# A new order of the work on four engines in an eight-core layer norm, attention and FFN kernel

## The chip, the cores and the metric

The kernel runs on all 8 cores of one Trainium2 chip. Each core makes 256 of the 2048 output rows. The time is that of the slowest core, in device microseconds (us). The engines of a core are TensorE (PE; PEld is its weight load), VectorE (DVE), ScalarE (ACT) and GpSimd (POOL). SyncE (SP) and the queues of ScalarE and GpSimd issue transfers. Every engine runs its own instructions in the order in which the program writes them; semaphores tie the engines together.

## The reference

Input x is (1, 2048, 512) float32. The FFN's weights are small integers with a scale per output and group of 128 inputs.

```python
xn = _layernorm(x, axis=-1)
# attention, d = 128, one head
qkv = jnp.einsum('bsc,cf->bsf', xn, Wqkv) + bqkv
attn = jax.nn.softmax(jnp.einsum('bqd,bkd->bqk', q, k) * scale, axis=-1)
s = jnp.einsum('bqd,dc->bqc', jnp.einsum('bqk,bkd->bqd', attn, v), Wo) + bo
# FFN, inner width 1792
gate_score = jax.nn.silu(jnp.einsum('bsh,ih->bsi', xn, Wg))
intermediate = gate_score * jnp.einsum('bsh,ih->bsi', xn, Wu)
g = _silu(jnp.einsum('bsi,hi->bsh', intermediate, Wd))
x = x + s * g
```

## The kernel before

**Tiling.** A core takes all 2048 rows of x, its own 256 first, in 16 tiles of 128 rows. They come in five groups, `GROUPS` = tiles 0-1, 2-3, 4-7, 8-11, 12-15, one transfer each from SyncE's queue, while ScalarE's queue loads wqkv and the scales. Every tile is normalised (GpSimd, or ScalarE for tiles 1, 3, 6, 10, 14), transposed by TensorE (`transpose_xn`) and split into a high float16 half (`xn_hi`, ScalarE) and the rest (`xn_lo`, VectorE), since float32 values are multiplied as three products of float16 halves (`SPLITS`). K and V are projected for all 16 tiles, Q for the own two. The same split is made of weights, q, k, v, the probabilities and h.

**Scales ahead of the projections.** The weights are brought into float16's range by powers of two that come from maxima: VectorE takes the maximum of wqkv and of the scale columns (`absmax`, L842 to L846), TensorE turns them (`turn_absmax`), VectorE takes the row maximum, TensorE spreads it (`spread_absmax`), and VectorE makes `fit` (L858 to L836). The high halves of the weights, and so every projection, wait for `fit_ready`.

**Attention.** The row maximum comes from a product of the high halves alone (`max_scores`, `reduce_scores`). Then `scores`, `subtract_maximum`, two exponentials (ScalarE), the low half (VectorE) and `weighted_values` run for eight pairs of key tiles (kp 0 to 7). `normalise_o`, `transpose_o`, `o_hi`, `split_o` and `attention_out` finish it.

**FFN.** Its work is a fixed list of items in pairs, `FFN_ITEMS`: for each of 14 inner tiles a gate (g) and an up (u) product for each of four input groups (pair = g and u of one group), and for each inner tile four products of the down projection (y, at = output block 0 to 3). Pairs 0 to 15 are the gate and up products of tiles 0 to 3, 16 to 19 y of tiles 0 and 1, 20 to 27 the gate and up products of tiles 4 and 5, and from 28 on two pairs of gate and up are followed by one of y; pair 33 is the second half of y of tile 2, pair 42 the first half of y of tile 4. Each product of an input group has its own scale, so every item is taken out of PSUM apart: by a scaled copy on ScalarE (`drain`), some of it into `y_part`, or by a scaled accumulation on VectorE (`accumulate`, L802). GpSimd adds what ScalarE left in `y_part` (`add_gate_up`, L415; `add_y`, L401, for tiles 2 to 11) and makes the low half of h (`h_lo`, L407). h = silu(g) * u is made for two tiles at a time (`silu(u)`, `make_h(u)`, `h_hi(u)`, `h_lo(u)`; u is tile / 2), and y of tiles 2u and 2u+1 needs `h_lo(u)`. PSUM banks are a ring of five for the main part of the FFN: a pair waits until the pair five before it is drained.

**What sets the order.** The order on each engine is written by loops over groups, kp and u. GpSimd's main FFN loop, for u from 2, is `h_lo(u-1)` and then `add_y` of tiles 2u-4 and 2u-3:

```python
            for u in range(MAIN, len(FFN_STEPS)):
                if u < PAIRS:
                    h_lo(u - 1)
                ...
                for tile in (2 * u - 4, 2 * u - 3):
                    if u > MAIN and not drained_by_vector(("y", tile, HT - 1)):
                        add_y(tile)
```

VectorE's accumulation of y of tiles 12 and 13 for output blocks 2 and 3 waits for the last `add_y` (tile 11). The large FFN weights are loaded from GpSimd's queue. g32, u32, silu32, h32, h16 and y_part lie in the memory of `x_rows`, so their first use must follow the transposes of the x_rows tiles under them.

## Time and profile before

| | |
|---|---|
| median of 3 runs | 115.39 us (114.86 to 127.56) |
| profiled execution | 115.44 us; span of its slowest core (core 6) 113.6 us |
| spans of the cores | 111.9 to 113.6 us, granted TensorE clock 0.954 to 0.972 |
| busy of 113.6 us, core 6 | TensorE 96.6, VectorE 90.4, ScalarE 81.4, GpSimd 64.0 |
| chain that ended last | TensorE 42%, VectorE 18%, GpSimd 18%, issue 10%, transfers 6%, ScalarE 3% |
| its largest lines | GpSimd's additions to ysum (L401) 15%, FFN products (L1161) 10%, V projection 7%, K and Q projection 7%, transfer of x 6% |

The span is the time from the first to the last instruction of a core. The profile gives for each engine when it was busy, for each instruction group what ended the idle time ahead of it (its releaser), and a chain that is followed back from the last instruction. The granted clock is a share of full speed. Matmul durations overlap with their neighbours', so runs of them are read from start to start.

### The profile page before, as it was taken

How to read it: one execution, taken by the hardware profiler on the slowest of the kernel's cores; microseconds unless marked ns; L12 is line 12 of the kernel's file. 1: busy time of each engine (PE TensorE's matmuls, PEld its weight loads, DVE VectorE, ACT ScalarE, POOL GpSimd, SP SyncE). 2: the span in 40 equal slices, each digit the busy share in tenths (PEclk: the TensorE clock that was granted, in tenths of full speed). 3: DMA queues.
4: the chain of work that ended last, by engine and by line, in shares of the span. 5: the costliest groups of instructions: out<-in, count | busy, mean ns of one | idle time of the engine just before them, and what ended most of it. 6: DMA issues, size and time to landing. Idle time of an engine off the chain costs nothing.

```text
span 113.6 us, 2745 instructions; the slowest of 8 cores (111.9 to 113.6 us)
## 1 busy us (share of the span) xinstructions
PE 96.6 (85%) x954; PEld 80.1 (70%) x954; DVE 90.4 (80%) x226; ACT 81.4 (72%) x169; POOL 64.0 (56%) x76
## 2 busy tenths in 40 slices
PE   6950799996899999999999999999999999986500
PEld 6940696775579679858987999988876878764300
DVE  0017889999798957649877897999799899999991
ACT  3001859666546837975899999987999898969840
POOL 4003589699937904405343000066199999998781
PEclk9999558999999999999999999999999999999985
DMA  1999999999999999999600000000000000000004
GB/s 31 193 268 278 311 373 215 207 249 229 180 164 169 169 160 194 178 164 167 127 5 0 6 0 0 0 3 6 0 0 0 6 0 3 0 0 0 9 27 158
DMA packets 6286, 12.07 MB, mean 106 GB/s; under 512 B 256, under 2 KB 2944, under 8 KB 6144
## 3 DMA queue, kind: packets, MB, share of 16 engines
q0 software_dynamic: 2224, 5.51, 30.5%
q1 hardware_dynamic: 3088, 5.24, 15.9%
q10 hardware_dynamic: 960, 1.14, 3.9%
q8 instruction: 8, 0.13, 0.4%
q14 instruction: 6, 0.05, 0.2%
HBM read 16.87 MB, written 0.52 MB: 153 GB/s over the span
## 4 chain that ended last, share of the span: by engine, by line
PE 42%; DVE 18%; POOL 18%; issue 10%; DMA 6%; ACT 3%; DVEq 0%; POOLq 0%
POOL ysum L401 15%; PE bank L1161 10%; PE bank L1096 7%; PE bank L1069 7%; DMA x_rows<-x 6%; PE bank L1033 5%; DVE bn L732 5%; PE bank L1257 5%; PE bank L1233 4%; DVE xnT L761 3%; DVE ysum L802 3%; PE bank L1114 1%; POOL h L407 1%; PE bank L1242 1%; DVE mean_var L740 1%
## 5 line engine op out<-in xcount | busy, mean ns | idle before, releaser
L1161 PE MATMUL bank<-xnT,gate_up 128*128 128x256 f16 x224 | 30.4, 272 | 1.0 <-DVE u L802 0.8
L1161 PEld LDWEIGHTS bank<-xnT,gate_up 128*128 128x128 f16 x224 | 20.8, 97 | 5.9 <-DVE u L802 2.5
L802 DVE SCALAR_TENSOR_TENSOR g<-bank,gate_dq,g 128x256 f32<-128x256 f32 x37 | 17.7, 478 | 6.0 <-PE bank L1161 5.1
L401 POOL TENSOR_TENSOR ysum<-ysum,y_part 128x1024 f32<-128x1024 f32 (+1 forms) x10 | 20.3, 2031 | 0.9
L802 DVE SCALAR_TENSOR_TENSOR u<-bank,up_dq,u 128x256 f32<-128x256 f32 x37 | 17.6, 475 | 0.0
L1161 PE MATMUL bank<-h,down 128*128 128x256 f16 x112 | 16.0, 272 | 1.6 <-DVE ysum L802 0.7
L407 POOL TENSOR_TENSOR h<-h 128x512 f16<-128x512 f32 x6 | 7.0, 1159 | 16.7 <-ACT h L581 16.7
L732 DVE BATCH_NORM_STATS2 bn<-x_rows 128x6 f32<-128x512 f32 x15 | 9.3, 678 | 8.0 <-DMA x_rows<-x 8.0
L560 ACT ACTIVATE y_part<-bank,down_dq 128x256 f32<-128x256 f32 x34 | 14.0, 480 | 2.0 <-PE bank L1161 2.0
L1033 PE MATMUL bank<-ident,x_rows 128*128 128x128 f32 x64 | 10.2, 303 | 5.5 <-POOL x_rows L342 4.8
L1069 PE MATMUL bank<-xnT,wqkv 128*128 128x256 f16 (+1 forms) x72 | 12.7, 326 | 1.1 <-DVE xnT L761 0.8
L1161 PEld LDWEIGHTS bank<-h,down 128*128 128x128 f16 x112 | 10.4, 97 | 4.3 <-DVE ysum L802 1.7
L1033 PEld LDWEIGHTS bank<-ident,x_rows 128*128 128x128 f32 x64 | 8.2, 157 | 6.7 <-issue 5.7
L1096 PE MATMUL bank<-wqkv,xnT 128*128 128x128 f16 x192 | 12.2, 219 | 0.2 <-DVE v L769 0.2
L1096 PEld LDWEIGHTS bank<-wqkv,xnT 128*128 128x128 f16 x192 | 11.4, 98 | 0.8 <-DVE v L769 0.5
L379 POOL TENSOR_TENSOR x_mul<-var_eps,minus_half 128x4 f32<-128x4 f32 (+1 forms) x5 | 4.5, 902 | 13.0 <-DVE minus_mean L751 13.0
L761 DVE TENSOR_TENSOR xnT<-bank,xnT 128x512 f16<-128x512 f32 x16 | 10.3, 681 | 1.9 <-ACT xnT L475 1.9
L475 ACT ACTIVATE xnT<-bank 128x512 f16<-128x512 f32 x16 | 8.9, 592 | 3.3 <-PE bank L1033 3.3
L1069 PEld LDWEIGHTS bank<-xnT,wqkv 128*128 128x128 f16 x72 | 6.6, 98 | 6.1 <-DVE xnT L761 1.3
L518 ACT ACTIVATE x_rows<-x_rows,x_add,x_mul 128x512 f32<-128x512 f32 x5 | 4.1, 812 | 8.7 <-POOL x_add L382 8.7
L369 POOL TENSOR_TENSOR k<-k 128x512 f16<-128x512 f32 (+1 forms) x5 | 4.8, 965 | 9.6 <-ACT k L507 9.6
L1040 PE MATMUL bank<-ones 128*128 128x128 f16 x100 | 8.5, 266 | 1.1 <-POOL ones_rows L328 1.1
(128 smaller groups left out, 185.3 us busy)
## 6 DMA issues: line engine op xcount, KB each, us to landing
x_rows<-x SPq DMA_DIRECT2D x3, 1024.0 KB, 17.6
gate_up<-gate_up_q POOLq DMA_DIRECT2D x1, 2560.0 KB, 31.9
down<-down_q POOLq DMA_DIRECT2D x1, 1792.0 KB, 32.7
x_rows<-x SPq DMA_DIRECT2D x2, 512.0 KB, 9.2
gate_up<-gate_up_q POOLq DMA_DIRECT2D x1, 1024.0 KB, 18.8
wqkv<-wqkv ACTq DMA_DIRECT2D x1, 768.0 KB, 9.7
x_res<-xT SPq DMA_DIRECT2D x1, 512.0 KB, 24.8
wo<-wo SPq DMA_DIRECT2D x1, 256.0 KB, 20.4
```

Source lines behind the costliest of these rows:

```text
L401: nc.gpsimd.tensor_tensor(ysum[:, js[0]:], ysum[:, js[0]:], y_part[:, tile % Y_RING, js[0]:], ALU.add).then_inc(s["y_added"], 1)
L407: nc.gpsimd.tensor_tensor(h16[:, u % H_RING, 1], h32[:, u % 2], h16[:, u % H_RING, 0], ALU.subtract).then_inc(s["h_lo_ready"], 1)
L475: nc.scalar.activation(xnT[:, 0, :, t * P:(t + 1) * P], xT_ps(t), ACT.Copy).then_inc(s["xn_hi_ready"], 1)
L560: nc.scalar.activation(dst, ffn_out(item), ACT.Copy, scale=scale).then_inc(s["act_drained"], 1)
L732: done = nc.vector.bn_stats(bn6[:, t, :], x_rows[:, t, :])
L761: nc.vector.tensor_tensor(xnT[:, 1, :, t * P:(t + 1) * P], xT_ps(t), xnT[:, 0, :, t * P:(t + 1) * P], ALU.subtract).then_inc(s["xn_lo_read ...
L802: nc.vector.scalar_tensor_tensor(dst, ffn_out(item), scale, dst, ALU.mult, ALU.add).then_inc(s["dve_drained"], 1)
L1033: last = nc.tensor.transpose(bank[xT_at(t)][:, i * P:(i + 1) * P], x_rows[:, t, i * P:(i + 1) * P], ident[:])
L1040: nc.tensor.matmul(o_ps[:, 0:P], ones16[:], ones16[:], start=True, stop=True)
L1069: last = nc.tensor.matmul(out, wqkv16[:, w, i, w0:w0 + D], xnT[:, a, i, rows], start=(i == 0 and (w, a) == (0, 0)), stop=(i == HT - 1 and ...
L1096: last = nc.tensor.matmul(v_ps[:, n * D:(n + 1) * D], xnT[:, a, i, t * P:(t + 1) * P], wqkv16[:, w, i, 2 * D:3 * D], start=(i == 0 and (a, ...
L1161: last = nc.tensor.matmul(ffn_out(item), w, moving, start=(part == 0), stop=(part == 1))
```

## The change

The mathematics, the tiles, the FFN's list of items and who does which item stay. What is changed:

- The loops on TensorE, VectorE, ScalarE and GpSimd give way to one written-out list of calls per engine. Grouped helpers become single ones: `row_statistics(t)`, `xn_lo(t)`, `project_v(t)`, `max_scores(c, qt)`, `attention_out(j)`, `store_q_hi` and `store_q32`. Waits that followed from the order are written into the helpers (`scales_ready`, `qkv_scales_ready`, `xn_lo_ready`, `k_hi_ready`). No wait is dropped for data that is needed; `scores(kp)` now asks for the low halves of its own key group alone.
- g32, u32, silu32 and h32 get memory of their own; y_part now lies first over x_rows, h16 behind it.
- ScalarE loads the SiLU table at the very start in place of the default one, so that one table load in the middle goes.
- VectorE takes the statistics of tile 2 ahead of the wqkv maximum, and mixes statistics, low halves and maxima of different groups.
- TensorE projects V of tiles 4 to 6 and turns tile 8 ahead of the K projection of tiles 4 to 7; the score product of a kp is followed at once by its maximum; `weighted_values` 4 to 7 stand among FFN pairs 18 to 41; `transpose_o` comes after pair 54, `attention_out` after pairs 69 to 72.
- GpSimd issues the second gate/up load behind `w_lo`, and adds y of tile 2 ahead of the split of h(2), y of tile 3 ahead of h(3), and so on up to tile 8 ahead of h(5).

```diff
-        with ExitStack() as rows_scope:
-            x_rows = sb("x_rows", [P, RT, HID], F32, rows_scope)
         g32 = sb("g32", [P, G_RING, 2, OWN], F32)
         u32 = sb("u32", [P, G_RING, 2, OWN], F32)
         silu32 = sb("silu32", [P, 2, OWN], F32)
         h32 = sb("h32", [P, 2, 2, OWN], F32)
+        with ExitStack() as rows_scope:
+            x_rows = sb("x_rows", [P, RT, HID], F32, rows_scope)
+        y_part = sb("y_part", [P, Y_RING, HT, OWN], F32)
         h16 = sb("h16", [P, H_RING, 2, 2, OWN], F16)
-        y_part = sb("y_part", [P, Y_RING, HT, OWN], F32)
...
+            w_lo(2, 3)
...
+            load_gate_up_rest()
...
+            add_y(2)
+            h_lo(2)
+            add_y(3)
+            h_lo(3)
+            add_y(4)
+            add_y(5)
+            h_lo(4)
+            for n in range(6, 9):
+                add_y(n)
+            h_lo(5)
+            for n in range(9, 12):
+                add_y(n)
...
+            row_statistics(0)
+            row_statistics(1)
+            aggregate(0)
+            moments(0)
+            row_statistics(2)
+            aggregate(1)
+            weights_absmax()
+            scales_absmax()
+            moments(1)
+            maximum_of_rows()
+            fit_qkv()
...
+            for n in range(24, 28):
+                ffn_pair(n)
+            weighted_values(6)
+            for n in range(28, 42):
+                ffn_pair(n)
+            weighted_values(7)
+            for n in range(42, 55):
+                ffn_pair(n)
+            transpose_o()
```

VectorE ahead of the power-of-two scales, first as it was and then as it is (absmax<-wqkv is the maximum of the weights, BN_STATS the statistics of a tile, row_max the maximum behind TensorE's turn):

```order
L749 TENSOR_SCALAR var_eps<-mean_var 128x2
L751 TENSOR_SCALAR minus_mean<-mean_var 128x2
L842 TENSOR_REDUCE absmax<-wqkv 128x1
L844 TENSOR_REDUCE absmax<-cols 128x1
L845 TENSOR_REDUCE absmax<-cols 128x1
L846 TENSOR_REDUCE absmax<-cols 128x1
L732 BN_STATS bn<-x_rows 128x6
L851 TENSOR_REDUCE row_max<-bank 4x1
L853 TENSOR_SCALAR row_diag<-ident,row_max 4x4
L740 BN_AGGR mean_var<-bn 128x2
```

```order
L871 TENSOR_SCALAR var_eps<-mean_var 128x2
L873 TENSOR_SCALAR minus_mean<-mean_var 128x2
L856 BN_STATS bn<-x_rows 128x6
L862 BN_AGGR mean_var<-bn 128x2
L952 TENSOR_REDUCE absmax<-wqkv 128x1
L956 TENSOR_REDUCE absmax<-cols 128x1
L957 TENSOR_REDUCE absmax<-cols 128x1
L958 TENSOR_REDUCE absmax<-cols 128x1
L871 TENSOR_SCALAR var_eps<-mean_var 128x2
L873 TENSOR_SCALAR minus_mean<-mean_var 128x2
L963 TENSOR_REDUCE row_max<-bank 4x1
```

The statistics and the aggregation of tile 2 moved from behind the maxima to ahead of them.

TensorE up to the K projection of tiles 4 to 7 (the first 128x512 row of xnT and wqkv; bank<-ident,x_rows are transposes, four to a tile, bank<-wqkv,xnT V projections, twelve to a tile), before and now:

```order
L1069 MATMUL bank<-xnT,wqkv 128x256 x12
L1033 MATMUL bank<-ident,x_rows 128x128 x12
L1096 MATMUL bank<-wqkv,xnT 128x128 x12
L1033 MATMUL bank<-ident,x_rows 128x128 x4
L1096 MATMUL bank<-wqkv,xnT 128x128 x12
L1114 MATMUL bank<-k,q 128x256 x2
L1069 MATMUL bank<-xnT,wqkv 128x512 x12
```

```order
L1344 MATMUL bank<-wqkv,xnT 128x128 x24
L1278 MATMUL bank<-ident,x_rows 128x128 x4
L1315 MATMUL bank<-xnT,wqkv 128x256 x12
L1278 MATMUL bank<-ident,x_rows 128x128 x12
L1360 MATMUL bank<-k,q 128x256
L1344 MATMUL bank<-wqkv,xnT 128x128 x36
L1278 MATMUL bank<-ident,x_rows 128x128 x4
L1360 MATMUL bank<-k,q 128x256
L1315 MATMUL bank<-xnT,wqkv 128x512 x12
```

36 V products and four transposes came ahead of the K projection that stood behind it.

GpSimd in the FFN's main part (h<-h is the split of h, ysum<-ysum,y_part an addition of y; 128x1024 is a whole tile), before and now:

```order
L407 TENSOR_TENSOR h<-h 128x512
L401 TENSOR_TENSOR ysum<-ysum,y_part 128x1024 x2
L407 TENSOR_TENSOR h<-h 128x512
L401 TENSOR_TENSOR ysum<-ysum,y_part 128x1024 x2
L407 TENSOR_TENSOR h<-h 128x512
L401 TENSOR_TENSOR ysum<-ysum,y_part 128x1024 x2
L407 TENSOR_TENSOR h<-h 128x512
L401 TENSOR_TENSOR ysum<-ysum,y_part 128x1024
L401 TENSOR_TENSOR ysum<-ysum,y_part 128x512 x3
```

```order
L404 TENSOR_TENSOR ysum<-ysum,y_part 128x1024
L410 TENSOR_TENSOR h<-h 128x512
L404 TENSOR_TENSOR ysum<-ysum,y_part 128x1024
L410 TENSOR_TENSOR h<-h 128x512
L404 TENSOR_TENSOR ysum<-ysum,y_part 128x1024 x2
L410 TENSOR_TENSOR h<-h 128x512
L404 TENSOR_TENSOR ysum<-ysum,y_part 128x1024 x3
L410 TENSOR_TENSOR h<-h 128x512
L404 TENSOR_TENSOR ysum<-ysum,y_part 128x512 x3
```

The same additions and splits stand there; each addition moved up by one or two places against the splits.

## Rows read from the trace of the kernel before

**Rows 1.** Busy time by stretches: us, then per engine (instructions), clock, DMA share
```profile
30.00:57.70 27.70, 27.56 (x282) 21.81 (x283) 22.20 (x55) 18.96 (x35) 11.98 (x16) 1.00 0.99 161
57.70:82.00 24.30, 24.11 (x265) 21.68 (x264) 20.84 (x50) 22.68 (x46) 6.55 (x9) 1.00 0.01 2
82.00:103.20 21.20, 19.87 (x170) 15.40 (x168) 19.55 (x47) 19.12 (x49) 20.75 (x11) 1.00 0.00 1
```

**Rows 2.** Timeline, 10 to 16 us: start, us, engine, line, operation, [idle before <-releaser]
```profile
10.47 1.75 DVE L842 TENSOR_REDUCE absmax<-wqkv 128x1 f32<-128x1536 f32 x1 [0.58 <-DMA wqkv<-wqkv]
12.31 0.63 ACT L525 ACTIVATE act_scrap<-x_rows 128x512 f32<-128x512 f32 x1 [0.42 <-DMA x_rows<-x]
12.45 0.68 DVE L732 BATCH_NORM_STATS2 bn<-x_rows 128x6 f32<-128x512 f32 x1
13.85 0.16 DVE L740 BATCH_NORM_AGGREGATE mean_var<-bn 128x2 f32<-128x6 f32 x1
15.74 0.63 DVE L836 TENSOR_SCALAR fit<-fit 128x3 int32<-128x3 int32 x1
```

**Rows 3.** Timeline: low half of tile 7, then the first 512-wide K projection
```profile
29.39 0.69 DVE L761 TENSOR_TENSOR xnT<-bank,xnT 128x512 f16<-128x512 f32 x1 [0.24 <-ACT xnT L475]
30.14 2.76 PE L1069 MATMUL bank<-xnT,wqkv 128*128 128x512 f16 x12 [0.53 <-DVE xnT L761]
```

**Rows 4.** Timeline of GpSimd from its first full stretch to its last addition
```profile
81.92 1.16 POOL L407 TENSOR_TENSOR h<-h 128x512 f16<-128x512 f32 x1 [2.76 <-ACT h L581]
83.04 4.85 POOL L401 TENSOR_TENSOR ysum<-ysum,y_part 128x1024 f32<-128x1024 f32 x2
...
100.82 6.59 POOL L401 TENSOR_TENSOR ysum<-ysum,y_part 128x1024 f32<-128x1024 f32 x4
```

**Rows 5.** Chain that ended last: start, us, what; one accumulation near the end
```profile
108.66 0.48 DVE ysum L802
```

**Rows 6.** Timeline of core 5, the same two releases by transfers
```profile
10.78 1.75 DVE L842 TENSOR_REDUCE absmax<-wqkv 128x1 f32<-128x1536 f32 x1 [0.77 <-DMA wqkv<-wqkv]
12.91 0.63 ACT L525 ACTIVATE act_scrap<-x_rows 128x512 f32<-128x512 f32 x1 [0.90 <-DMA x_rows<-x]
```

**Rows 7.** Chain that ended last: runs of transposes, V projections, weighted values
```profile
35.77 0.87 PE bank L1033 x8
...
36.64 1.34 PE bank L1096 x24
...
73.42 0.69 PE bank L1257 x12
```

**Rows 8.** Timeline: one Q projection, normalise_o, split_o, y of tile 2 and what follows
```profile
20.34 1.48 PE L1069 MATMUL bank<-xnT,wqkv 128*128 128x256 f16 x12 [0.16 <-POOL wqkv L357]
...
75.66 0.61 DVE L969 TENSOR_SCALAR o_norm<-bank,inv_sum 128x128 f32<-128x128 f32 x2
78.00 0.48 DVE L975 SCALAR_TENSOR_TENSOR o<-bank,bqkv_sc,o 128x256 f16<-128x256 f32 x1
79.01 0.60 PE L1161 MATMUL bank<-h,down 128*128 128x256 f16 x4
79.24 0.60 ACT L575 ACTIVATE bank<-g 128x512 f32<-128x512 f32 x1 [0.54 <-POOL u L415]
79.77 1.55 ACT L560 ACTIVATE y_part<-bank,down_dq 128x256 f32<-128x256 f32 x4
82.31 0.48 DVE L802 SCALAR_TENSOR_TENSOR g<-bank,gate_dq,g 128x256 f32<-128x256 f32 x1 [0.57 <-PE bank L1161]
```

**Rows 9.** DMA issues: out<-in, engine, operation, KB, us from issue to landing
```profile
gate_up<-gate_up_q POOLq DMA_DIRECT2D x1, 2560.0 KB, 31.9
```

**Rows 10.** Busy time by stretches around the first work of TensorE; clock is 1.00 when full
```profile
7.30:12.00 4.70, 0.00 (x0) 0.00 (x0) 3.30 (x7) 0.81 (x1) 1.77 (x4) 0.91 0.95 278
16.00:17.00 1.00, 1.00 (x12) 1.00 (x10) 1.00 (x3) 0.59 (x1) 1.00 (x2) 0.50 1.20 360
18.00:20.00 2.00, 1.85 (x16) 1.42 (x16) 1.96 (x6) 1.98 (x4) 1.99 (x3) 1.00 1.04 211
```

1062 lines of the change are left out of this document (658 added, 404 removed).

## Prediction

> **What bounds the kernel now.** All times are of core 6, the slowest, with a span of 113.6 us; its run took 115.44 us, so 1.84 us lie outside the span, and it stands at the median of the three runs (115.39). I read first the busy time of each engine by stretches [rows 1]. From 30.0 to 82.0 TensorE is busy 27.56 + 24.11 = 51.67 of 52.0 us: it is the bound there, with VectorE at 22.20 of 27.7 us in the first of these stretches. From 82.0 to 103.2 GpSimd is busiest (20.75 of 21.2), while TensorE (19.87), VectorE (19.55) and ScalarE (19.12) each have little left. Ahead of 30 the timeline shows a chain [rows 2]: the wqkv maximum starts at 10.47, when the weights land; the power-of-two scales are made by 16.37 (15.74 + 0.63), and VectorE then works almost without a gap up to the low half of tile 7, at 29.39 + 0.69 = 30.08, which the K projection of tiles 4 to 7 waits for; it starts at 30.14 [rows 3]. So the start of the full stretch of TensorE hangs on VectorE's own queue behind the scales.
>
> At the other end, GpSimd's timeline [rows 4] runs from 81.92 to 100.82 + 6.59 = 107.41 with no wait shown: four splits of h and ten additions of y. The chain of waits then goes over to VectorE's accumulations, of which the last but one, y of tile 13 for output block 2, ends at 108.66 + 0.48 = 109.14 [rows 5]; SiLU, product, sum and store take the 4.5 us to the end. VectorE was almost full itself (19.55 of 21.2 up to 103.2), so GpSimd and VectorE share the end.
>
> **The change, part by part.**
>
> 1. *VectorE's start.* The statistics of tile 2 (group 1 of x) now stand ahead of the wqkv maximum. Group 1 had not landed when the maximum started: ScalarE's mean of tile 3 waits for the same group until 12.31 [rows 2]. So VectorE stands idle until then, runs the statistics (0.68) and one aggregation (0.16), and starts the maximum at about 13.15, 2.7 us later than 10.47. This is no accident of core 6: on core 5 the weights release VectorE at 10.78 and group 1 releases ScalarE at 12.91 [rows 6]. Behind the maximum 0.3 us comes back, since tile 2 is no longer between maximum and row_max, and the spreading product no longer waits behind the transposes of tile 1. Scales at 16.37 + 2.4 = 18.75.
>
> 2. *From the scales to tile 7.* Before: 30.08 - 16.37 = 13.7 us. The new order puts two more operations ahead of tile 7's low half, the split of v of group 1 (about 0.4 us) and the statistics of tile 12 (0.6), and I take back 0.7 us of short waits and of overlap between neighbours: 13.95 us, low half of tile 7 at 32.7. The K projection of tiles 4 to 7 also has a transpose and a small score product ahead of it: it starts at 33.15, **3.0 us later**.
>
> 3. *What TensorE does in the meantime.* Ahead of that projection stand now the V projections of tiles 4, 5 and 6 and the transposes of tile 8. A V projection of two tiles takes 1.34 and eight transposes take 0.87 [rows 7], so this is 3 x 0.67 + 0.44 = 2.44 us of work taken out of the full stretch. Net for TensorE: 3.0 - 2.44 = **0.6 us late**.
>
> 4. *Up to the second half of y of tile 2.* These four products (pair 33) start at 79.01 [rows 8]. From 30.14 that is 48.87 us. The changed order puts behind this point the last weighted_values (12 products, 0.69 [rows 7]) and the turning of o (two transposes, a quarter of 0.87): 48.87 - 2.44 - 0.91 = 45.5 us. 33.15 + 45.5 = 78.65; I add 0.2 for waits that the finer interleaving makes (bounds 0 and 2.0: VectorE had 27.7 - 22.20 = 5.5 us free from 30.0 to 57.7, of which the late start takes 3.0 and the wo scales that move in there about 1; what is left is little for a queue that TensorE waits for at every tile). Pair 33 starts at **78.85 against 79.01**.
>
> 5. *GpSimd's tail.* The addition of y of tile 2 now precedes the split of h(2). It can start when ScalarE has drained y of tile 2, the last half of it behind a SiLU that waits for GpSimd's last gate/up addition. Before, the SiLU started at 79.24 and took 0.60, and two of the four drains take 0.78 [rows 8]. GpSimd's additions now come behind the split of h(1) one by one, about 0.25 later: 79.5 + 0.60 + 0.78 + 0.1 = 81.0, where before the split started at 81.92. The work behind is the same 25.5 us ([rows 4]: 81.92 to 107.41), so GpSimd alone would end at 106.5, **0.9 us sooner**. The price: y of tile 4 needs the split of h(2), which now ends at 84.5, so TensorE waits about 1 us at that pair; it has 21.2 - 19.87 = 1.33 us to give [rows 1]. Later the split of h(5) stands behind the addition of tile 8 and ends at about 102.3 (81.0 + seven additions of 2.4 + four splits of 1.16 by [rows 4]); y of tile 10 starts there.
>
> 6. *VectorE's tail.* Its first accumulation of tile 7 was at 82.31 [rows 8]; the one that frees the SiLU ended at 109.14: 26.83 us. The same accumulation now follows make_h(2), which waits for the SiLU behind GpSimd's last gate/up addition, at 79.5 + 0.60 + 0.65 = 80.75. But normalise_o (its two products take 0.61 at 75.66, with the reciprocal about 0.8) and split_o (0.48 at 78.00, 0.4 by its pitch) [rows 8] come inside the tail: + 1.2 us. 80.75 + 26.83 + 1.2 = 108.8, **0.3 us sooner** than 109.14. GpSimd's end and the accumulations that wait for it, 106.5 + 3 x 0.48, come to 107.9, so VectorE sets the end.
>
> The last 4.5 us are unchanged. Edits costed at nothing: one table load taken out of ScalarE's queue between 30.0 and 57.7 (ScalarE is busy 18.96 of 27.7 us there [rows 1], so it is hidden; without that slack its time would be a gain); the home of its own for g32, u32, silu32 and h32, which only lets pairs be drained before the last x_rows are turned; the second gate/up load, issued some us later, behind w_lo; it takes 31.9 us to land [rows 9] and is needed first behind the exponentials, while transfers had ended before 57.7 (DMA share 0.01 from there on [rows 1]); the down load alike. If that cover were gone, a late landing would show as a wait at pair 20.
>
> Sum on the span: 113.6 - 0.3 = 113.3, and with 1.84 outside it **115.1 us**.
>
> **The rivals.**
>
> *The late scales don't cost (faster, 112.7).* If group 1 lands no later than the weights in the changed kernel, or VectorE makes up the delay, then step 1 costs nothing, TensorE's full stretch begins at 30.75 and everything behind is 2.4 us sooner: 115.1 - 2.4 = 112.7. For it: up to 12 us the loads are issued by the same queues in the same order and from core 6 to core 5 the landing of group 1 moves by 0.6 us. Against it: on both cores of [rows 2, 6] the weights come first by 1.8 and 2.1 us.
>
> *TensorE comes back to full clock too late (slower, 117.7).* The granted clock is at 0.50 (1.2 GHz) from 16 to 17 and at 1.00 (2.4 GHz) from 18 [rows 10], after 4.7 us without a product (7.3 to 12.0). Now TensorE has almost nothing to do between 12.9 and 17.0, as it waits for the later maximum. If the half clock lasts over the K, V and Q projections of tiles 0 and 1 (1.48, 1.34 and 1.48 at full clock [rows 7, 8]), each takes twice as long; VectorE's statistics cover some of the 4.3 us, and with 2.6 of it on the path this ends at 117.7. It decides if the clock is not up by about 23, when w_lo releases V. The warm-up products and the transposes from 17.0 on speak against that. The Trainium skill (TensorE: Matmul & The Clock Gate, Part 1: The HAM clock gate) says the clock falls to half after an idle stretch and comes back only after sustained work; rows 10 agree with it for the kernel before. By that rule the second idle stretch puts the return off.
>
> *The additions ahead of the splits starve TensorE (slower, but within 2%: 115.1 + 1.5 = 116.6).* In step 5 each split of h comes one or two additions (about 2.4 each, half of 4.85 [rows 4]) later relative to y. If TensorE's 1.33 us of slack is already used by its drains, then the 1 us at tile 4 and about 0.5 us at tile 10 go on to the end: + 1.5. For it: VectorE has but 1.65 us idle from 82.0 to 103.2.
>
> **How the numbers follow.** No change of note as worked out: 0.48. Late scales without cost: 0.26. Late clock: 0.13. Starved TensorE: 0.13. Two per cent of 115.4, about what a measurement of this kernel can tell, is 2.3 us. Faster than 113.1: 0.26. Within: 0.48 + 0.13 less 0.06 of these cases that run over, with bound 2.0 of step 4, = 0.55. Slower than 117.7: 0.13 + 0.06 = 0.19. The range reaches from the fast rival to the slow one: 112.5 to 117.8; the likeliest case has 114.3 to 116.6 (step 4's bounds and 0.6 either way at the tail).
>
> **What would show it.** Step 1: wqkv's maximum starts near 13.1 after a wait for x_rows, scales near 18.7. Steps 2 and 3: the first 512-wide K projection near 33, with 36 V products ahead of it. Step 4: pair 33 near 79. Step 5: GpSimd without a gap from about 81 to 106.5. Step 6: last accumulation near 108.8. I am wrong if the maximum starts before 11, if the clock is low past 23, or if TensorE shows over 2 us of waits between 33 and 79.

## The result and the profile after

The changed kernel takes 117.0 to 117.1 us, the kernel before 114.9 to 115.8 in the same comparison: a ratio of 1.013, with a 95% interval of 1.008 to 1.018. Some executions of either kernel, here three of the five of the changed one, showed a lower granted clock on some cores and took some per cent longer; they are left out of every ratio here, and where a kernel has no others, only its trace is read. The prediction was 115.1 us, a change of -0.3; the change is about +1.5 us. The time lies inside the range (112.5 to 117.8) and inside two per cent, but the sign was wrong.

| | before | changed |
|---|---|---|
| profiled execution, slowest core | core 6, span 113.6 us | core 5, span 115.1 us |
| spans of the cores | 111.9 to 113.6 us | 112.9 to 115.1 us |
| busy TensorE, VectorE, ScalarE, GpSimd | 96.6, 90.4, 81.4, 64.0 | 96.9, 90.9, 80.5, 63.6 |
| chain that ended last: TensorE, VectorE, GpSimd | 42, 18, 18% | 56, 16, 5% |

Busy times are the same to one us. Only the place of the work moved. All rows in this section are of core 5 of the changed kernel. First VectorE's timeline at the start, which answers to [rows 2]:

```profile
12.38 0.69 DVE L856 BATCH_NORM_STATS2 bn<-x_rows 128x6 f32<-128x512 f32 x1 [2.22 <-DMA x_rows<-x]
13.21 1.72 DVE L952 TENSOR_REDUCE absmax<-wqkv 128x1 f32<-128x1536 f32 x1
...
17.88 0.17 DVE L947 TENSOR_SCALAR fit<-fit 128x3 int32<-128x3 int32 x1
```

VectorE stands idle for 2.22 us until group 1 of x lands, and the maximum of the weights starts at 13.21 instead of 10.47. The scales are ready at 17.88 + 0.17 = 18.05 instead of 16.37. Then the timeline at the low half of tile 7, which answers to [rows 3]:

```profile
32.18 0.68 DVE L878 TENSOR_TENSOR xnT<-bank,xnT 128x512 f16<-128x512 f32 x1
...
33.19 2.75 PE L1315 MATMUL bank<-xnT,wqkv 128*128 128x512 f16 x12
```

The K projection starts 3.05 us later than before. Now the stretch from it to pair 33, as busy time by stretches with the columns of [rows 1]: first the kernel before, then the changed one, with the stretch that answers to the last of [rows 1]:

```profile
30.14:79.01 48.87, 48.68 (x518) 40.78 (x519) 40.41 (x98) 38.73 (x73) 18.17 (x23) 1.00 0.56 91
```

```profile
33.19:81.04 47.85, 46.05 (x466) 37.48 (x464) 40.28 (x91) 38.13 (x71) 18.16 (x23) 1.00 0.51 83
82.00:103.20 21.20, 20.70 (x190) 17.46 (x189) 20.44 (x51) 20.29 (x52) 19.92 (x11) 1.00 0.00 1
```

Before, TensorE is idle for 0.19 us of it, now for 1.80. Who it waits for, in the list of waits of TensorE from 33 to 82 us (line <- engine, tile and line waited for: us in total, times, longest):

```profile
PE bank L1308 <- DVE wo_max L1039: 0.9, 1, 0.9
PE bank L1360 <- ACT k L533: 0.4, 1, 0.4
PE bank L1408 <- DVE u L918: 0.2, 1, 0.2
PE bank L1360 <- DVE max_parts L900: 0.2, 1, 0.2
```

The waits of this stretch are what step 4 had priced at 0.2 us together. The two large ones belong to one chain. Here it is, from the chain that ended last, 52 to 60 us (start, us, what):

```profile
52.78 0.81 ACT L623
...
54.28 0.68 ACT k L533
...
55.00 0.40 PE bank L1360
...
55.43 1.30 DVE max_parts L900 x2
...
57.02 0.49 DVE max_less L1007
...
57.53 1.82 DVE neg_max L1011 x2
59.35 0.21 DVE wo_max L1039
...
59.60 0.38 PE bank L1308 x2
```

L623 is ScalarE's load of the exp table. K of tiles 12 to 15 is stored behind it. In the kernel before that load came behind the store, as ScalarE's timeline has it (L631 is the load):

```profile
50.24 0.78 ACT L500 ACTIVATE k<-bank,bqkv_sc,qkv_unscale 128x512 f16<-128x512 f32 x1 [0.82 <-PE bank L1069]
...
55.59 1.28 ACT L631 ACT_TABLE_LOAD   x1
```

In the changed kernel the last score maximum waits for K, VectorE reduces it, makes the negative maxima (`neg_max`), then the maximum of Wo, and TensorE spreads that ahead of the first scores. Look at neg_max: two small operations take 1.82 us. In the kernel before the same pair is this row of VectorE's timeline:

```profile
55.10 0.48 DVE L917 TENSOR_SCALAR neg_max<-ident,max_less 128x128 f16<-128x128 f32 x2
```

The end, in GpSimd's timeline, answers to [rows 4]:

```profile
82.70 2.37 POOL L404 TENSOR_TENSOR ysum<-ysum,y_part 128x1024 f32<-128x1024 f32 x1 [1.52 <-ACT y_part L596]
85.02 1.17 POOL L410 TENSOR_TENSOR h<-h 128x512 f16<-128x512 f32 x1
...
100.65 2.36 POOL L404 TENSOR_TENSOR ysum<-ysum,y_part 128x1024 f32<-128x1024 f32 x1 [0.29 <-ACT y_part L596]
102.96 1.16 POOL L410 TENSOR_TENSOR h<-h 128x512 f16<-128x512 f32 x1
104.97 4.10 POOL L404 TENSOR_TENSOR ysum<-ysum,y_part 128x512 f32<-128x512 f32 x3 [0.84 <-ACT y_part L596]
```

GpSimd's last addition ends at 104.97 + 4.10 = 109.07 (107.41 before). It now has gaps. The chain that ended last no longer runs over its additions from tile 3 on, but over TensorE from 86.33 to 103.5 and over VectorE from there. Both are nearly full: in the stretch from 82.0 to 103.2 above TensorE is busy for 20.70 of 21.2 us and VectorE for 20.44.

**The kernel by stretches.** Each column is the median over the eight cores of the profiled execution, from the timelines. g(4) is GpSimd's addition of g of tile 4. The stretches behind the K projection agree between the cores of one kernel within 0.1 us, so they can be compared from run to run. The two ahead of it do not: from the maximum to the K projection it is 18.5 to 19.7 us on the cores before, and 19.0 to 20.1 now.

| stretch | before | changed |
|---|---|---|
| start to the wqkv maximum | 10.3 | 12.7 |
| from there to the first 512-wide K projection | 19.3 | 19.3 |
| from there to g(4) | 45.7 | 43.5 |
| from there to the addition of y of tile 2 | 7.2 | 6.0 |
| from there to the end of the last addition of y | 24.4 | 26.3 |
| from there to the end of VectorE's last operation | 4.0 | 3.8 |

So on the median core 2.4 us are lost ahead of the K projection and 1.7 come back behind it, where 2.44 us of TensorE's work had been taken out. On the slowest cores, which set the time, 3.05 us are lost (30.14 to 33.19) and 1.5 come back. Why the K projection is later on some cores than on others stands with the rivals below.

### The profile page after: what moved, and what is told of

The parts are those of the page before. It is cut to its first block, busy times and chain, and to the rows that moved or that the text cites. A ratio compares the mean times of both kernels' runs of the same rounds, so it can differ in the third digit from the quotient of the medians.

```text
span 115.1 us, 2819 instructions; the slowest of 8 cores (112.9 to 115.1 us)
## 1 busy us (share of the span) xinstructions
PE 96.9 (84%) x954; PEld 81.9 (71%) x954; DVE 90.9 (79%) x226; ACT 80.5 (70%) x168; POOL 63.6 (55%) x76
## 3 DMA queue, kind: packets, MB, share of 16 engines
q10 hardware_dynamic: 960, 1.14, 4.1%
## 4 chain that ended last, share of the span: by engine, by line
PE 56%; DVE 16%; DMA 10%; issue 5%; POOL 5%; ACT 5%; SPq 0%; ACTq 0%; DVEq 0%; POOLq 0%
PE bank L1408 24%; DMA x_rows<-x 10%; PE bank L1315 6%; PE bank L1278 5%; PE bank L1433 5%; PE bank L1344 4%; PE bank L1457 4%; DVE bn L856 3%; DVE ysum L918 2%; DVE xnT L878 2%; POOL ysum L404 2%; PE bank L1286 2%; DVE max_parts L900 2%; DVE neg_max L1011 2%; PE bank L1442 2%
## 5 line engine op out<-in xcount | busy, mean ns | idle before, releaser
L404 POOL TENSOR_TENSOR ysum<-ysum,y_part 128x1024 f32<-128x1024 f32 (+1 forms) x10 | 20.4, 2035 | 3.2 <-ACT y_part L596 2.7
L1408 PE MATMUL bank<-h,down 128*128 128x256 f16 x112 | 15.4, 272 | 2.2 <-DVE h L1067 1.1
L418 POOL TENSOR_TENSOR g<-g,y_part 128x256 f32<-128x256 f32 x5 | 3.6, 725 | 24.1 <-ACT y_part L596 24.1
L596 ACT ACTIVATE y_part<-bank,down_dq 128x256 f32<-128x256 f32 x34 | 14.6, 490 | 1.2 <-issue 1.2
L1278 PE MATMUL bank<-ident,x_rows 128*128 128x128 f32 x64 | 10.8, 312 | 4.6 <-POOL x_rows L342 4.6
L1344 PE MATMUL bank<-wqkv,xnT 128*128 128x128 f16 x192 | 12.3, 219 | 0.0
L1315 PEld LDWEIGHTS bank<-xnT,wqkv 128*128 128x128 f16 x72 | 7.2, 102 | 4.2
L1286 PE MATMUL bank<-ones 128*128 128x128 f16 x100 | 9.0, 275 | 1.1 <-POOL ones_rows L328 1.1
L1286 PEld LDWEIGHTS bank<-ones 128*128 128x128 f16 x100 | 8.7, 130 | 1.2 <-POOL ones_rows L328 1.1
L342 POOL TENSOR_SCALAR x_rows<-x_rows,x_mul,x_add 128x512 f32<-128x512 f32 x11 | 8.4, 767 | 0.5
## 6 DMA issues: line engine op xcount, KB each, us to landing
gate_up<-gate_up_q POOLq DMA_DIRECT2D x1, 1024.0 KB, 18.5
```

Of the source, the lines that this page charges most:

```text
L342: nc.gpsimd.tensor_scalar(x_rows[:, t, :], x_rows[:, t, :], x_mul[:, t:t + 1], x_add[:, t:t + 1], ALU.mult, ALU.add).then_inc(s["xn_ready" ...
L404: nc.gpsimd.tensor_tensor(ysum[:, js[0]:], ysum[:, js[0]:], y_part[:, tile % Y_RING, js[0]:], ALU.add).then_inc(s["y_added"], 1)
L596: nc.scalar.activation(dst, ffn_out(item), ACT.Copy, scale=scale).then_inc(s["act_drained"], 1)
L1278: last = nc.tensor.transpose(bank[xT_at(t)][:, i * P:(i + 1) * P], x_rows[:, t, i * P:(i + 1) * P], ident[:])
L1286: nc.tensor.matmul(o_ps[:, 0:P], ones16[:], ones16[:], start=True, stop=True)
L1315: last = nc.tensor.matmul(out, wqkv16[:, w, i, w0:w0 + D], xnT[:, a, i, rows], start=(i == 0 and (w, a) == (0, 0)), stop=(i == HT - 1 and ...
```

## The experiments

The question: is the loss the late start (steps 1 to 3), and why does the rest give back less than it should (steps 4 to 6)? "A" is the changed kernel, "B" the one before; ratios are to B on the same chip.

**1. The start alone, in both kernels.** In B, the statistics of tile 2 go ahead of the maximum:

```diff
             statistics(0)
+            row_statistics(1)
+            aggregate(1)
...
-            row_statistics(1, 0, 1)
...
-            row_statistics(1, 1, 2)
-            moments(1)
+            moments(1, False)
```

> The kernel before with one edit: on VectorE the statistics and aggregation of tile 2 ahead of the wqkv maximum. Theory A: the maximum starts 2.7 us later, the scales 2.4 us later, and the whole kernel is later by 2.0 to 2.6 us: ratio 1.017 to 1.023. Rival B (slack behind the start takes it up): later by under 1.0 us, ratio under 1.009.

Measured: 1.019 (1.015 to 1.024), 118.2 us. The maximum starts at 12.3 to 14.1 on the eight cores, and the stretches from the K projection on are those of B. The edit costs 2.2 us by itself, as step 1 says. And A, which has it too, is 0.6% below this kernel: the rest of the change would be a gain of some 0.7 us, though the two intervals overlap.

In A, VectorE's and ScalarE's order of the start is put back (VectorE's part is shown; on ScalarE tile 1 is normalised first again):

```diff
             moments(0)
-            row_statistics(2)
-            aggregate(1)
             weights_absmax()
             scales_absmax()
-            moments(1)
+            row_statistics(2)
             maximum_of_rows()
+            aggregate(1)
+            moments(1)
```

> The changed kernel with the start as before on VectorE (wqkv maximum first, then the statistics of tile 2) and on ScalarE (tile 1 normalised ahead of the statistics of tile 3); all else stays changed. Theory A (the late maximum is on the path that ends last): the maximum starts near 10.6 in place of 13.2, the first 512-wide K projection near 30.9 in place of 33.2, and the span shrinks by 1.8 to 2.4 us, to 112.7 to 113.3: a ratio to the kernel before of 0.992 to 0.997. Rival B (the middle is held by VectorE and ScalarE, the start is made good there anyway): the projection starts as early, but the span shrinks by less than 0.8 us, ratio over 1.005.

Measured: 1.004 (1.002 to 1.006), 116.4 us. Half way. The maximum starts at 10.9 (median), but the K projection comes 21.4 us behind it instead of 19.3. TensorE's and VectorE's timeline of core 1 say why:

```profile
19.61 1.66 PE L1315 MATMUL bank<-xnT,wqkv 128*128 128x256 f16 x12
22.67 1.50 PE L1344 MATMUL bank<-wqkv,xnT 128*128 128x128 f16 x24 [1.40 <-POOL wqkv L357]
```

```profile
24.79 0.49 DVE L885 SCALAR_TENSOR_TENSOR v<-bank,qkv_unscale,v 128x256 f16<-128x256 f32 x1 [1.51 <-ACT v L548]
```

In A's order V stands ahead of Q, and V's weights are the last that GpSimd splits. With the maximum late TensorE hardly waits there (not at all on core 5, 0.25 us on core 4); with the maximum early it is the next wait.

**2. GpSimd's order in the tail, in both kernels.** In A the splits go back ahead of the additions; in B the additions go ahead of the splits.

```diff
-            add_y(2)
             h_lo(2)
+            add_y(2)
             add_y(3)
             h_lo(3)
             add_y(4)
             add_y(5)
             h_lo(4)
-            for n in range(6, 9):
-                add_y(n)
+            add_y(6)
+            add_y(7)
             h_lo(5)
-            for n in range(9, 12):
+            for n in range(8, 12):
                 add_y(n)
```

> The changed kernel with GpSimd's splits of h ahead of the additions again, as the kernel before has them from h(2) on. Theory D (additions first make y of later tiles late, and GpSimd stands 0.84 us before its last additions): TensorE's wait for the split of h(5) (0.77 us) and the one at y of tile 4 (0.3 us) go, span shrinks by 0.5 to 1.0 us, ratio 1.004 to 1.009. Rival (VectorE sets the end and is not freed by it): span within 0.3 us, ratio 1.010 to 1.016; slower if the additions then hold back y_part and ScalarE: ratio over 1.016.

> Only GpSimd's order is changed, in the kernel before: the addition of y of tile 2 goes ahead of the split of h(2), and the splits behind it stand between the additions as in the changed kernel; everything else is as before. In the kernel before this addition starts 7.2 us behind GpSimd's first gate/up addition of the tail, in the changed kernel 6.0. Theory G (step 5 of the prediction, GpSimd is the bound of the tail): its queue starts about 1.1 us sooner and ends as much sooner, ratio to the kernel before 0.990 to 0.994. Rival T (each split of h comes one addition of 2.4 us later and TensorE, which has 1.3 us to give, waits for it): the gain is eaten, ratio 0.998 to 1.015, and TensorE shows waits for h of more than 1 us together behind 84.

Measured: A with the splits first 1.030 (1.027 to 1.033); B with the additions first 1.012 (1.009 to 1.016). Each order loses in the other kernel: theories D and G both fell, and the slower cases of their rivals came. In A the split of h(2) then waits 3.1 us for ScalarE (GpSimd's timeline, core 4):

```profile
84.50 1.16 POOL L410 TENSOR_TENSOR h<-h 128x512 f16<-128x512 f32 x1 [3.13 <-ACT h L617]
```

In the kernel before it waits too, 2.76 us [rows 4], but counted from g(4) it starts after 6.1 us there and after 7.6 here. In both, ScalarE drains y of tile 2 between the SiLU and the high half of h(2); in A that SiLU starts 4.5 us behind g(4), in B 3.4.

In B GpSimd starts its additions 1.6 us sooner, more than step 5 hoped, but TensorE pays (its waits from 30 to 116 us):

```profile
PE bank L1167 <- POOL h L407: 2.7, 2, 2.1
```

That is the third rival of the prediction, and it came true in B; in A the same waits are 0.30 and 0.77 us. The longest wait in both is at y of tile 10, for the split of h(5). Counted from g(4), TensorE gets there after 26.1 us in B and 26.8 in A, and the split ends after 28.1 in B and 27.4 in A. So one half of the difference is that TensorE comes later, which goes with the weighted values and the attention output that A puts between the pairs (not tried alone), and the other half that GpSimd is sooner. The order of GpSimd is only right together with the orders of its neighbours.

**3. TensorE's waits between 33 and 81 us.** The largest wait is for the maximum of Wo, so first all of Wo's scaling in A was moved behind, among the exponentials:

```diff
             ffn_pair(12)
             project_v(13)
-            turn_wo_absmax()
             project_v(14)
             project_v(15)
-            spread_wo_absmax()
             scores(0)
             subtract_maximum(0)
+            turn_wo_absmax()
...
             maximum()
-            wo_maximum()
-            fit_wo()
```

> The changed kernel with the maximum of Wo turned, spread and fitted during the exponentials (behind the first score products, as the kernel before has it) in place of ahead of them, where TensorE stood 1.1 us at the spreading product for VectorE's row maximum. Theory C (that stall is on the path): the first subtract_maximum ends 1.0 to 1.5 us earlier, and the span shrinks by 0.8 to 1.3 us; ratio to the kernel before 1.001 to 1.006. Rival (the time comes back at the exponentials, which are bound by ScalarE): span within 0.4 us of the changed kernel's, ratio 1.009 to 1.017.

Measured: 1.017 (1.013 to 1.020), no gain. The wait for wo_max is gone and the time is not: the stretch from K to g(4) takes 43.6 us, where it took 43.5, and the next stretch 6.3 instead of 6.0. In place of the wait for wo_max stand waits for u (0.7, where it was 0.2), p (0.3) and neg_max (0.2); that for k (0.4) stays, and neg_max still takes 1.14 and 0.76 us.

Then the head of the chain, one edit on ScalarE:

```diff
-            load_table("exp")
             store_k_hi(4)
             store_k32(4)
+            load_table("exp")
```

> The changed kernel with K of tiles 12 to 15 stored ahead of the exp table load, timed once more. Theory K (the missed term of step 4 is this chain, 1.5 us): ratio 0.998 to 1.003, where the changed kernel has 1.013. Rival (a denser TensorE loses it again elsewhere): 1.008 to 1.014.

Measured: 0.9996 (0.9975 to 1.0017), 115.9 us. **This one edit undoes the whole loss.** The stretch from K to g(4) is 41.9 us on seven cores and 42.1 on the eighth, 1.55 less than in A. TensorE's waits for k and for wo_max are both gone from its list:

```profile
PE bank L1408 <- DVE u L918: 0.2, 1, 0.2
PE bank L1360 <- DVE max_parts L900: 0.2, 1, 0.2
```

The same kernel had been timed twice before. The first gave 1.014 with an interval too wide to tell (1.003 to 1.025); the second gave no ratio. But in the traces, cores 0 and 1 of the first and cores 0 to 3 of the second already had 41.9 to 42.0 us in this stretch, where the other cores had 43.9 to 44.4.

> The changed kernel with one edit: ScalarE stores K of tiles 12 to 15 (high part and float32) ahead of the exp table load instead of behind it. Theory K (TensorE's waits between 33 and 81 hang on one chain: table load, store of k, last maximum of the scores, largest values, wo maximum's turn): the whole stretch from the first 512-wide K projection to GpSimd's first gate/up addition of the tail is 1.0 us shorter, as in the run that had this edit with others (42.5 against 43.5), ratio 1.002 to 1.006 where the changed kernel has 1.013. Rival (that gain came from something else in that run; here only the 0.35 us wait for k goes): 1.009 to 1.012.

> The same kernel as a_k_first, again, for an interval that tells. Theory K: the stretch from the first 512-wide K projection to GpSimd's first gate/up addition of the tail takes 41.9 us on cores with an undisturbed clock, 1.5 less than the changed kernel's 43.5, so the ratio is 0.998 to 1.003 where the changed kernel has 1.013. Rival: 1.010 to 1.014.

**4. The long neg_max.** TensorE's wait for k was only 0.35 us, so 1.2 of the 1.55 us come from elsewhere. One view shows durations of a line as least/median/most ns. It is here of the changed kernel, and then of the kernel of experiment 3:

```profile
L1011 DVE TENSOR_SCALAR neg_max<-ident,max_less x2: 759/949/1139, 57.5 to 58.6; 128x128 f16<-128x128 f32 x2
```

```profile
L1011 DVE TENSOR_SCALAR neg_max<-ident,max_less x2: 279/282/285, 58.1 to 58.3; 128x128 f16<-128x128 f32 x2
```

The same two operations take 1.90 us together, or 0.56. Beside the long ones stands GpSimd, which in the changed kernel works without a gap from 56.75 to 59.27:

```profile
56.75 0.72 POOL L418 TENSOR_TENSOR g<-g,y_part 128x256 f32<-128x256 f32 x1 [2.76 <-ACT y_part L596]
57.43 1.16 POOL L369 TENSOR_TENSOR k<-k 128x512 f16<-128x512 f32 x1
58.55 0.72 POOL L418 TENSOR_TENSOR u<-u,y_part 128x256 f32<-128x256 f32 x1
```

The first neg_max starts at 57.53, under the split of k that ends at 58.59, and ends at 58.67. The second ends at 59.35, just behind GpSimd's addition (59.27). With K stored early GpSimd begins at 58.38, behind the start of both. To see which it is, the table load or this meeting, GpSimd's order alone was changed in A, the table load left where it is:

```diff
-            add_gate_up("g", 2)
             split_k(4)
+            pool.wait_ge(s["shift_ready"], 1)
+            add_gate_up("g", 2)
             add_gate_up("u", 2)
```

> The changed kernel with GpSimd's order alone changed: the split of k(4) ahead of the addition of g of tile 2, and both additions of tile 2 behind the writing of the negative maxima, for which GpSimd waits. ScalarE's exp table load stays where it is. Theory P (the two writes of the negative maxima took 1.14 and 0.76 us only because GpSimd worked at the same time): they take 0.28 us each, the wo maximum is 1.3 to 1.6 us earlier relative to the scores, TensorE's wait of 0.95 us at the spreading goes, and the stretch from the K projection to GpSimd's first gate/up addition of the tail is 42.3 to 42.6 instead of 43.5; ratio 1.002 to 1.006. Rival L (the table load alone sets the stretch, the long writes are hidden): 43.2 or more and a ratio of 1.010 to 1.014.

Measured: 1.003 (1.000 to 1.006), the stretch 42.5 us. Theory P holds in the durations, the wait, the stretch and the ratio. One of its numbers missed: the wo maximum starts 1.16 us ahead of the first score product instead of 0.63, which is 0.5 us more and not 1.3 to 1.6. It is 1.6 us earlier counted from the K projection, as the scores moved up too. VectorE's timeline (core 1):

```profile
57.40 0.23 DVE L1008 TENSOR_SCALAR max_less<-max_col,shift_less 128x2 f32<-128x2 f32 x1
57.67 0.48 DVE L1012 TENSOR_SCALAR neg_max<-ident,max_less 128x128 f16<-128x128 f32 x2
58.06 0.27 DVE L1040 TENSOR_REDUCE wo_max<-bank 1x1 f32<-1x128 f32 x1
```

So 1.0 of the 1.55 us is the meeting of VectorE and GpSimd. The remaining 0.55, by difference, is the late K itself: TensorE's wait for k (0.35) is still there in this run, and the wait for wo_max is gone.

**5. The end.** In A the last SiLU started 0.57 us late because the issue of a store stood ahead of it on ScalarE.

```diff
             for n in range(3):
                 final_silu(n)
-            store_out(0)
             final_silu(3)
+            store_out(0)
             store_out(1)
```

> The changed kernel with one edit: ScalarE's last SiLU stands ahead of the issue of the first store. In the changed kernel it started at 111.49, 0.57 us after its input, since the issue waits for GpSimd's sum. Theory E (this order sets the end): the end comes 0.4 to 0.6 us sooner, ratio 1.007 to 1.010 where the changed kernel has 1.013. Rival: GpSimd's second product and sum, or the stores, set the end anyway, 1.012 to 1.015.

Measured: 1.013 (1.010 to 1.016), and only 0.1 us less behind the last addition (3.72 instead of 3.8). The rival has the ratio right. The wait is real, but another path is almost as long: with the store out of the way, the chain that ended last comes from VectorE's accumulation for output block 2 and runs over the SiLU, products and sums behind it.

**6. Other orders of the start, and a version that is faster.** Two combinations came first. One put Q ahead of V and left K of tiles 2 and 3 behind the V of these tiles; the next added the edits of experiments 3 and 5.

> The changed kernel with the whole start as before: beside the order of VectorE and ScalarE that was undone alone already (1.0036, where VectorE waited 1.5 us at 24.8 for ScalarE's v, whose products stood ahead of those of Q and waited 1.4 us for the last part of wqkv), TensorE projects Q ahead of V of tiles 0 to 3 again and ScalarE stores K and Q ahead of v. Theory S: that wait goes and the first 512-wide K projection starts about 20.0 behind the wqkv maximum instead of 21.4, ratio 0.990 to 0.997. Rival V: VectorE's own work ahead of tile 7 and the V products taken ahead fill that time anyway, ratio 1.001 to 1.005.

> The changed kernel with three edits: the whole start as before, the K projection of tiles 12 to 15 stored ahead of ScalarE's exp table load, and the last SiLU ahead of the first store. If the parts add up (about 1.9 us of the start by theory S, 0.35 of the table load by TensorE's wait for k at 55.0, 0.5 of the end) the ratio is 0.984 to 0.990, faster than both kernels. If the table load's wait only moves, as the wo maximum's did, 0.988 to 0.995; if theory S falls too, 0.997 to 1.003.

Measured: 1.037 (1.035 to 1.040) and 1.017 (1.013 to 1.021). Theory S fell, and both ratios are above every range given. The K projection came 22.5 to 24.8 us behind the maximum. TensorE's wait moved to the second V product, whose bank waited for a split that now stood behind four statistics, and VectorE then waited for tile 4 (both rows are of the first kernel, core 7):

```profile
27.02 2.72 PE L1344 MATMUL bank<-wqkv,xnT 128*128 128x128 f16 x24 [2.83 <-DVE v L885]
```

```profile
31.18 0.69 DVE L878 TENSOR_TENSOR xnT<-bank,xnT 128x512 f16<-128x512 f32 x1 [4.31 <-ACT xnT L503]
```

Next, the start as in experiment 1 with the table edit and the end, alone and with two variants: the V products of tiles 4 to 6 behind the K projection again, and h(5) split ahead of the addition of y of tile 8.

> The changed kernel with VectorE's and ScalarE's start as in the run that undid it (1.0036), K of tiles 12 to 15 stored ahead of the exp table load, and the last SiLU ahead of the first store. If the parts add up (start 0.95%, chain of the table load 1.0 us, end 0.1 us) the ratio is 0.992 to 0.996, slightly faster than the kernel before. If they overlap, 1.000 to 1.004.

> As the run beside it, but with TensorE's start as before too: Q ahead of V, K of tiles 2 and 3 ahead of V of these, and the V products of tiles 4 to 6 behind the K projection of tiles 4 to 7 instead of ahead. This undoes steps 2 and 3 of the prediction. The K projection should start 19.3 us behind the wqkv maximum, as before, instead of 21.4, and from there to the end takes 2.44 us more (the three V products). Theory: the products taken ahead were worth nothing once the maximum is early, as VectorE's longer list ahead of tile 7 takes as much as they save; the ratio is within 0.004 of its neighbour's. Rival (they were a gain of up to 2 us): 1.010 to 1.015.

> As a_start_k_tail, with one edit more: GpSimd splits h(5) ahead of the addition of y of tile 8 instead of behind it. In the changed kernel TensorE waited 0.77 us for this split at 104.3 (y of tile 10), behind a stretch in which it had no other wait. Theory: that wait goes, 0.3 to 0.7 us sooner, ratio 0.003 to 0.006 below its neighbour's. Rival: GpSimd's last additions, which come 1.1 us later relative to their drains, set the end, and nothing is gained (within 0.002) or up to 0.5 us is lost.

Measured: 1.000 (0.997 to 1.002), 1.026 (0.996 to 1.056) and 1.020 (1.015 to 1.024). The first is level with B, but this does not tell the sum of the parts: in its trace the stretch from K to g(4) takes 41.9 us on cores 2 and 3 and 43.6 to 44.4 on the others, and core 5 of them had a granted clock of 0.83 from 50 to 55 us. The second shows no gain from undoing steps 2 and 3, but its interval settles nothing: the K projection did come 18.4 to 19.3 us behind the maximum, and TensorE then waited 1.2 us for score maxima and 1.4 for low halves. The third is a clear loss of 2% against its neighbour, where its rival had at most 0.5 us. GpSimd's timeline (core 6) shows why; the split of h(5) comes before ScalarE has its high half:

```profile
101.79 1.16 POOL L410 TENSOR_TENSOR h<-h 128x512 f16<-128x512 f32 x1 [2.28 <-ACT h L617]
102.91 5.17 POOL L404 TENSOR_TENSOR ysum<-ysum,y_part 128x1024 f32<-128x1024 f32 x3
```

The addition of tile 8 stands behind it now. VectorE waits 1.8 us for that addition and TensorE 2.1 us for VectorE, while TensorE's waits for h shrank only from 1.1 to 0.8 us in all. The addition ahead of the split is right there too.

A repeat of the first gave no ratio, but the spans of cores 0 to 3 were 112.0 us on average against 112.9 of B.

> The same kernel as a_start_k_tail, again. With the start's 1.0036 and 1.5 us of the chain it should have 0.989 to 0.992; 0.998 to 1.002 if the first measurement (0.9996) holds.

The last start takes what both kernels have: V of tiles 4 to 6 ahead as in A, Q ahead of V and K(2,3) ahead of V(2,3) as in B, and VectorE's split of v(0) between two pairs of statistics. The other edits are those of experiments 1, 3 and 5.

```diff
             project_k(0)
+            project_q()
             project_v(0)
             project_v(1)
-            project_q()
+            project_k(1)
+            transpose_xn(4)
             project_v(2)
             project_v(3)
-            transpose_xn(4)
-            project_k(1)
```

> As a_start_k_tail, with a start of its own: TensorE projects Q, V and K in the order K(0,1), Q, V(0,1), K(2,3), and then turns tile 4 and projects V(2,3); VectorE takes the low half of tile 3 and two of the four statistics ahead of the split of v(0), the other two behind it; ScalarE stores in the same order. TensorE's wait of 1.4 us for the last part of wqkv at 21.3 and VectorE's of 1.5 us for v at 24.8 should both be gone, and the K projection of tiles 4 to 7 should start 20.0 to 20.4 us behind the wqkv maximum instead of 21.4: ratio 0.009 to 0.012 below its neighbour's. Rival: as in the two runs with older orders of the start, a later wait takes the place (of VectorE for the high half of tile 4 or 5), and the ratio is its neighbour's or above.

> The version with this edit, the last SiLU ahead of the first store, and TensorE's start in the order K, Q, V, K, V. On cores 0 to 3 of its first run it was 1.0 us below the kernel before. Where all cores have the same clock: ratio 0.984 to 0.992; rival: 0.997 to 1.003.

Measured: the first of the two gave no ratio, 111.6 us on average on cores 0 to 3 against 112.9 of B. The second: **0.988 (0.985 to 0.991), 114.4 us**, faster than both kernels, by 1.2% against B. The K projection comes 20.4 us behind the maximum (median) where it was 21.4, and TensorE's wait for the split weights is 0.29 us instead of 1.40 (core 3):

```profile
21.31 1.47 PE L1317 MATMUL bank<-xnT,wqkv 128*128 128x256 f16 x12 [0.29 <-POOL wqkv L357]
```

From K to g(4) it takes 42.4 us, 0.5 more than with the changed kernel's start; what makes that is open.

## Why the prediction was wrong

**Steps 1 to 3 gave the right time, in part by luck.** The maximum of the weights was forecast for 13.15 and came at 13.21. Step 1 let 0.3 us come back between it and the scales; it was 1.06, and the scales came 0.7 us sooner than forecast (18.05 for 18.75). Step 2 had 14.4 us from the scales to the K projection; it took 15.14, 0.7 more. Two misses cancelled, and the K projection was right to 0.04 us (33.19 for 33.15). The edit alone in B cost 2.2 us, where step 1 had 2.4.

**Step 4 failed, in its term "I add 0.2 for waits that the finer interleaving makes".** Pair 33 started at 81.04, not 78.85. The stretch took 47.85 us for 45.7, above even the upper bound of 2.0. TensorE's idle time in it rose by 1.80 - 0.19 = 1.6 us, where 0.2 had been allowed. Its work shrank less than summed, by 0.7 us (46.05 busy for 48.68 - 3.35 = 45.33); what makes that is open. I had looked for the price in the wrong place: in VectorE's free time over 27.7 us. That was ample. What cost was one chain of dependent operations. I had listed "one table load taken out of ScalarE's queue" as free and had not asked what the remaining one now stood ahead of. K of tiles 12 to 15 was behind it, and behind K everything up to the first scores. With K late, the negative maxima and the small operation ahead of them met three GpSimd operations; the negative maxima alone took 1.3 us more than in the kernel before. One swap of two calls took 1.55 us out of the stretch, and the ratio went from 1.013 to 1.000. The stretch from K to pair 33 is then 80.76 - 34.51 = 46.25 us on core 1 of that run, near the 45.7 of the forecast.

**Step 5 was right in its kind, but not in its last part.** The addition of y of tile 2 starts 1.66 us behind pair 33, for 2.15 forecast. TensorE waited 0.30 us at y of tile 4 (1 forecast), and 0.77 at y of tile 10. But GpSimd did not run without a gap: it waited 0.29 and 0.84 us for ScalarE's drains, and the 25.5 us became 26.37. With pair 33 late by 2.2 it ended at 109.07 instead of 106.5.

**Step 6 held, and was late only by what it inherited.** VectorE was to set the end, 26.83 + 1.2 = 28.03 us behind make_h(2). VectorE's and ScalarE's timeline at that place:

```profile
82.44 0.68 DVE L932 TENSOR_TENSOR h<-bank,u 128x512 f32<-128x512 f32 x1
...
107.53 3.36 DVE L918 SCALAR_TENSOR_TENSOR ysum<-bank,down_dq,ysum 128x256 f32<-128x256 f32 x8
...
110.53 0.39 ACT L674 ACTIVATE bank<-ysum 128x256 f32<-128x256 f32 x1 [0.76 <-DVE ysum L918]
```

From make_h(2) to the SiLU that the accumulation of y of tile 13 for block 2 releases it is 28.09 us. The eight accumulations follow one another at about 0.4 us; the fifth, the first that needs GpSimd's last addition, starts at 109.24, when that addition (109.07) is over, so VectorE's own queue set the end, with 0.2 us to spare. All of it came 1.7 us later than forecast, since make_h(2) did (82.44 for 80.75). The last 4.5 us did not change (110.53 to 115.1, where it was 109.17 to 113.6).

**The rivals.** The late scales did cost. The late clock came true in part. On core 5 it was at 0.50 (1.2 GHz) from 16 to 21, 0.66 on average from 21 to 23 and 1.00 (2.4 GHz) from 23 on, against full clock from 18 in [rows 10]:

```profile
16.00:19.00 3.00, 2.72 (x19) 2.65 (x20) 2.18 (x10) 1.87 (x3) 1.99 (x5) 0.50 1.07 255
...
21.00:23.00 2.00, 2.00 (x14) 1.64 (x13) 1.97 (x8) 1.12 (x2) 2.00 (x3) 0.66 1.09 217
23.00:25.00 2.00, 2.00 (x32) 1.93 (x31) 1.15 (x6) 0.13 (x1) 1.33 (x3) 1.00 1.08 222
```

That is full speed just before the rival's limit of 23. TensorE is busy all the time from 19 to 25, so what it does at half clock comes later: its first K projection takes 1.89 us here, and 1.47 on core 0, where the clock was at 0.88 from 19 to 20 and full from 20. VectorE's split of v then waits for it; first core 5, then core 0, each in VectorE's timeline:

```profile
25.38 0.49 DVE L885 SCALAR_TENSOR_TENSOR v<-bank,qkv_unscale,v 128x256 f16<-128x256 f32 x1 [1.20 <-ACT v L548]
```

```profile
23.66 0.49 DVE L885 SCALAR_TENSOR_TENSOR v<-bank,qkv_unscale,v 128x256 f16<-128x256 f32 x1 [0.25 <-ACT v L548]
```

All eight cores line up. On cores 0, 2 and 4 this wait is 0.25 us and the 512-wide K projection comes 19.03 to 19.05 us behind the maximum; on cores 5 and 7, with the latest clock, it is 1.20 and 1.29 us and the projection comes after 19.98 and 20.07. So the late clock went with about 1.0 us on the slowest core, where the rival had 2.6; that is more than the 0.7 us by which step 2 was short, and no run changed the clock alone. In B with the maximum late (experiment 1) the clock was as late (core 1: 0.50 up to 21, 0.54 from 21 to 22), but VectorE had enough to do ahead of its split of v, and the projection came after 18.9 us on every core.

The additions ahead of the splits cost TensorE 1.1 us of waits in this kernel, against 2.7 in the kernel before. The case that came, a chain through a table load, was none of the rivals, though the prediction's last mark, over 2 us of TensorE's waits between 33 and 79, pointed at its place; 1.8 us were enough.

Sum: steps 1 to 3 as forecast, +2.2 in step 4, -0.4 behind it. That is 113.3 + 1.8 = 115.1 us of span, as measured. With K stored ahead of the table load the ratio is 1.000 (0.9975 to 1.0017), where the forecast was 115.1 / 115.39 = 0.997: this one term is most of what the prediction missed.

## What to carry to other kernels

When an order is rewritten, do not price the waits by an engine's free time over a stretch; follow the longest chain of dependent operations through it, and ask of each table load or issue that stays which result now stands behind it. An early operation that must wait for a transfer costs what the queue behind it waits. Compare the cores of one execution with each other as well: here that showed which wait grew with the late clock. And an order that is a gain on one engine can be a loss with the neighbours' old order (GpSimd's additions: +1.2% in one kernel, -1.7% in the other), so such edits are tested together.

## What the runs showed of the hardware

Some VectorE operations that start while GpSimd works are lengthened to the end of GpSimd's operation, and the profile books it as busy time, not as a wait. It was seen here on TENSOR_SCALAR. One of 128x128, float32 to float16, takes 0.28 us with GpSimd idle at its start (kernel before, experiments 3 and 4), and 1.14 and 0.76 us under GpSimd's TENSOR_TENSOR. max_less, one of 128x2 ahead of it, took 0.48 us instead of 0.23 under the addition that ended at 57.47. It is not so for every operation: max_col, a TENSOR_REDUCE of 128x10, started at 56.82 under the same addition and took its usual 0.16 us. The way to find it is the spread of durations within one line, not the list of waits. The Trainium skill (SBUF — State Buffer, SBUF: two separate sides) says that a VectorE operation in a mode that uses two ports, or with two inputs in SBUF, shares a port pair with GpSimd as an exclusive lock, held for the whole instruction, and that the later one blocks fully. By that rule the two operations, if they run in such a mode (which no run here shows), end right behind GpSimd's, at 58.59 and 59.27. The trace agrees: they end at 58.67 and 59.35.
